# Graph attention: adjacency loaded in sixteen transfers of two steps instead of eight of four

**Trace summary.** The page is one execution under the profiler, slowest core; times in us unless marked ns, Lnnn a source line. Parts: engine busy times, 40 slices in busy tenths (PEclk is TensorE's granted clock), DMA queues, the critical chain, the costliest instruction groups (busy, mean ns, idle before and its releaser), DMA issues.

```text
span 241.0 us, 10416 instructions; the slowest of 8 cores (232.6 to 241.0 us)
## 1 busy us (share of the span) xinstructions
PE 188.3 (78%) x4574; PEld 179.2 (74%) x4574; DVE 213.0 (88%) x236; ACT 204.6 (85%) x349; POOL 194.7 (81%) x292
## 2 busy tenths in 40 slices
PE   5999877885749666798497676995999299999920
PEld 5599546774749666798497676995999299999920
DVE  1489889999999999999999994999999378999875
ACT  2289979999999999999999999999999999912040
POOL 3439999999999999999993999089999999992000
PEclk9988877999997995999979977999799779999985
DMA  6999999820297099203970990059408900001001
GB/s 98 264 319 235 74 79 82 78 27 3 22 88 69 3 83 73 29 3 30 86 68 3 87 86 10 4 46 91 46 5 65 105 12 3 5 3 49 3 4 44
DMA packets 4413, 14.95 MB, mean 62 GB/s; under 512 B 400, under 2 KB 1808, under 8 KB 3472
## 3 DMA queue, kind: packets, MB, share of 16 engines
q0 software_dynamic: 2064, 8.39, 41.3%
q1 hardware_dynamic: 2304, 5.90, 9.0%
HBM read 38.93 MB, written 0.52 MB: 164 GB/s over the span
## 4 chain that ended last, share of the span: by engine, by line
PE 39%; DVE 28%; issue 25%; POOL 4%; DMA 2%; SPq 0%; DVEq 0%; ACT 0%
PE psum L936 30%; DVE shared L647 10%; DVE G L725 5%; DVE G L720 4%; PE psum L870 4%; PE psum L854 3%; POOL kept L428 3%; DMA own_xT_sb<-own_xT 2%; DVE kept L639 2%; PE psum L845 2%; DVE x_part L663 1%; DVE kept L614 1%; DVE psum L712 1%; POOL wide_F L381 1%; DVE sum_F L737 1%
## 5 line engine op out<-in xcount | busy, mean ns | idle before, releaser
L505 ACT ACTIVATE kept<-s_rows,d_steep 128x512 uint8<-128x512 f32 x263 | 162.6, 724 | 0.0
L374 POOL TENSOR_SCALAR kept<-s_rows,d_steep 128x512 uint8<-128x512 f32 x185 | 124.5, 686 | 0.1
L936 PE MATMUL psum<-G,kept 128*128 128x66 f16 x2048 | 74.5, 199 | 17.6 <-issue 11.4
L936 PEld LDWEIGHTS psum<-G,kept 128*128 128x128 fp8e4 x2048 | 70.7, 101 | 18.8 <-issue 18.8
L936 PE MATMUL psum<-F,shared 128*128 128x66 f16 x2048 | 73.2, 198 | 9.3 <-issue 9.3
L639 DVE TENSOR_TENSOR kept<-psum,kept 128x2048 int32<-128x2048 int32 (+1 forms) x33 | 73.2, 2217 | 6.3 <-PE psum L870 6.3
L936 PEld LDWEIGHTS psum<-F,shared 128*128 128x128 fp8e4 x2048 | 70.5, 101 | 9.9 <-issue 9.8
L647 DVE TENSOR_TENSOR shared<-kept,psum 128x2048 int32<-128x2048 int32 (+1 forms) x33 | 73.2, 2219 | 0.6
L870 PE MATMUL psum<-identb,edge 128*128 128x128 bf16 x256 | 22.2, 236 | 10.3 <-DVE shared L647 6.1
L870 PEld LDWEIGHTS psum<-identb,edge 128*128 128x128 bf16 x256 | 16.8, 106 | 12.2 <-issue 6.3
L428 POOL TENSOR_SCALAR kept<-s_rows,d_steep 128x512 uint8<-128x512 f32 x30 | 20.2, 687 | 6.7 <-DVE s_rows L601 6.6
(11 more groups left out here) (96 smaller groups left out, 92.6 us busy)
## 6 DMA issues: line engine op xcount, KB each, us to landing
edge<-adj POOLq DMA_DIRECT2D x7, 1024.0 KB, 17.2
shared<-xT SPq DMA_DIRECT2D x7, 512.0 KB, 11.9
edge<-adj POOLq DMA_DIRECT2D x2, 512.0 KB, 19.9
shared<-xT SPq DMA_DIRECT2D x2, 256.0 KB, 5.5
own_xT_sb<-own_xT SPq DMA_DIRECT2D x2, 256.0 KB, 10.2
y<-own_x SPq DMA_DIRECT2D x1, 512.0 KB, 18.9
out<-y SPq DMA_DIRECT2D x1, 256.0 KB, 2.0
out<-y SPq DMA_DIRECT2D x2, 128.0 KB, 1.9
```

The source lines that it names most:

```text
L374: last = nc.gpsimd.tensor_scalar(to, s, 1.0, dd, ALU.mult, ALU.add)
L505: last = nc.scalar.activation(to, s, ACT.Relu, bias=dd)
L936: last = nc.tensor.matmul(acc[n][:, col:col + BC], masks[:, h, u, b * P:(b + 1) * P, e], values[:, q * QB + u * E + e, h].rearrange("p s c ...
```

**Timings so far.**

- time, median of 3 runs: 244.3 us (243.56 to 246.55)
- the profiled execution: its own time: 243.14 us
- its span, slowest core (core 6); all cores: 241.0 us; 232.6 to 241.0 us
- busy PE / DVE / ACT / POOL: 188.3 / 213.0 / 204.6 / 194.7 us
- ACT busy, 20 us stages from 60 to 200 us: 20.00 us in each
- ACT busy, 200 to 220 us; 220 to 241 us: 13.42 us; 2.73 us
- DVE busy, 120 to 140, 140 to 160, 160 to 180, 180 to 200, 200 to 220 us: 19.79, 16.06, 19.38, 14.12, 19.83 us
- DMA busy share in the same five stages: 0.61, 0.24, 0.56, 0.57, 0.02
- edge transfers (software queue): 2,064 packets, 8.39 MB, 41.3% of 16 engines' span
- instruction fetches (queue q8): 36 packets, 0.59 MB, 1.0%
- POOL waits for PE transposes ahead of an edge load: 11.1 us, 2 times

**Task.**

```python
def _L0_gnn_ref(h, adj, W, a):
    N, IN_DIM, OUT_DIM, K = (3072, 128, 32, 4)
    n = h.shape[0]                                   # 8192
    Wh = (h @ W.T).reshape(n, K, OUT_DIM).transpose(1, 0, 2)
    score_src = jnp.einsum('knd,kd->kn', Wh, a[:, :OUT_DIM])[:, :, None]
    score_dst = jnp.einsum('knd,kd->kn', Wh, a[:, OUT_DIM:])[:, None, :]
    e = jax.nn.leaky_relu(score_src + score_dst, 0.2)
    e = jnp.where((adj == 0)[None, :, :], -jnp.inf, e)
    alpha = jnp.nan_to_num(jax.nn.softmax(e, axis=-1), nan=0.0)
    h_prime = jnp.einsum('kij,kjd->kid', alpha, Wh)
    return h_prime.transpose(1, 0, 2).reshape(n, K * OUT_DIM)

x = _layernorm(x + _L0_gnn_ref(x, adj, L0_gnn_W, L0_gnn_a), axis=-1)
```

**Change tried.** The edges are cut in sixteen chunks of two steps, and the ring holds four of them, so that its bytes stay the same. The layout in memory is such that one row of one block of 128 rows is contiguous for one chunk: 1,024 bytes written, 4,096 read. Before, a partition's whole chunk was contiguous, 8,192 bytes written; only chunk 0, which came as two halves, had pieces of 1,024 bytes. The loads are issued behind other steps, two of them in place of one. In steps 16, 20, 24 and 28 ScalarE takes 8 tiles and GpSimd 8, in place of 9 and 7.

```diff
-CQ = 4
+CQ = 2
...
-    NC, NS, NL, NT = 2, 6, 4, 2
+    NC, NS, NL, NT = 4, 6, 4, 2
...
-    LOAD_AT = {2: 6, 3: 9, 4: 13, 5: 16, 6: 20, 7: 24}
+    LOAD_AT = {4: 5, 5: 7, 6: 9, 7: 11, 8: 13, 9: 15, 10: 16, 11: 18, 12: 20, 13: 22, 14: 24, 15: 26}
...
-        return 10 if k < QUADS else 9
+        return 10 if k < QUADS else 9 - (k % 4 == 0)
...
-                nc.gpsimd.dma_start(edge[:, c % NC], adj[c]).then_inc(edge_loaded[c % NC], 16)
+                nc.gpsimd.dma_start(edge[:, c % NC], adj[c].rearrange("b p e -> p b e")).then_inc(edge_loaded[c % NC], 16)
...
-            half = CHUNK // 2
-            nc.gpsimd.dma_start(edge[:, 0, :, 0:half], adj[0, :, :, 0:half]).then_inc(first_loaded, 16)
-            nc.gpsimd.dma_start(edge[:, 0, :, half:], adj[0, :, :, half:]).then_inc(edge_loaded[0], 16)
-            for c in range(1, NC):
+            for c in range(NC):
                 load_edges(c)
...
-                if k == 0:
-                    pe.wait_ge(first_loaded, 16)
-                elif k % CQ == 0 or k == CQ // 2:
+                if k % CQ == 0:
                     pe.wait_ge(edge_loaded[c % NC], 16 * (c // NC + 1))
...
-    adj = given("adj", [groups * quads // CQ, P, IB, CQ * QB * P], i32)
+    adj = given("adj", [groups * quads // CQ, IB, P, CQ * QB * P], i32)
...
-        edges = adj[rows].reshape(groups, IB, P, quads // CQ, CQ * QB * P).transpose(0, 3, 2, 1, 4)
+        edges = adj[rows].reshape(groups, IB, P, quads // CQ, CQ * QB * P).transpose(0, 3, 1, 2, 4)
```

More of the change, by code:

```diff
@@ L191, in gat_layernorm @@
         edge_loaded = [sem(f"edge_loaded{n}") for n in range(NC)]
-        first_loaded = sem("first_loaded")
         a_set = sem("a_set")
@@ L1003 @@
         rows = slice(c * own, (c + 1) * own)
-        edges = adj[rows].reshape(groups, IB, P, quads // CQ, CQ * QB * P).transpose(0, 3, 2, 1, 4)
+        edges = adj[rows].reshape(groups, IB, P, quads // CQ, CQ * QB * P).transpose(0, 3, 1, 2, 4)
         maps.append({"xT": xT, "own_xT": flat(x[rows].T), "own_x": flat(x[rows].reshape(own // P, P, d_in).transpose(1, 0, 2)),
-                     "adj": flat(edges).reshape(groups * quads // CQ, P, IB, CQ * QB * P), "params": params})
+                     "adj": flat(edges).reshape(groups * quads // CQ, IB, P, CQ * QB * P), "params": params})
     r = run_bass_kernel_spmd(nc, maps, core_ids=list(range(CORES)))
```

**Predicted.** The prediction took ScalarE, and behind it TensorE and VectorE delayed by TensorE's fetch stops, to set the second half's pace. It summed 244.3 - 7 = 237.3 us and predicted 237.5 us, range 231.5 to 244.5 us.

**Outcome.** New time over old: 1.0187, so slower.

The kernel after takes 248.24 us (median of 4 runs, 247.54 to 248.57), the kernel before 243.93 us in the runs taken beside it: a ratio of 1.0187, with a 95% interval of 1.0139 to 1.0234. It is slower, by 4.3 us. In some executions the cores of one die are slower whatever the kernel; medians contain such runs and ratios are meant without them, but with small packets alone (experiment 1) only one run of four was free of it, at 245.45 us, 0.9% above the median before. The profiled execution took 248.57 us, its longest core (core 1) spans 246.7 us; core 0 beside it spans 232.4 us.

The account below looks back on a forecast made before the run.

Parts of the forecast that it names:

- the side that had a chance of 0.07: Whole kernel: slower than the kernel before by over 2%, chance 0.07.
- What bounds: Second half: ScalarE's comparisons, then TensorE and VectorE ending some 16 us later; TensorE's instruction-fetch stops total 11.8 us.
- Packets of an eighth of the size let a fetch through sooner; about 7 of 11.8 us of stops come back: TensorE, second half: instruction fetches stand behind much less in smaller edge packets, giving back about 7 of 11.8 us.
- the term of -7 us: TensorE's fetch stops in the second half: the time expected back, taken off 244.3 us.
- ScalarE's four tiles don't count until TensorE has caught up: ScalarE, second half: giving up 4 tiles of 0.724 us ends it 2.9 us earlier, counting only once TensorE catches up.
- GpSimd has room for the additional issues: GpSimd, second half: its slack holds seven more load issues of about 0.6 us each.
- The other side: Edge loads: small packets dearer for DMA, queues busy nearly all the time, fetches late every step; about 250 us, chance 0.07.

Follow-up runs that it names:

- experiment 1: Kernel before with each later edge chunk issued as two halves at the same place, so all pieces have 1,024 bytes: 247.14 us, ratio 1.0141.

**Why the prediction was wrong.**

The measured 248.24 us (4.3 us over the 243.93 us of the kernel before) lie outside the range of 231.5 to 244.5 us, on the side that had a chance of 0.07. The main cause is where the new order puts the edge loads, with their packets of 1,024 bytes: with loads at 125, 131 and 142 us, in the stage in which TensorE should catch up, the stops in which TensorE waits for its own instructions grew there, between 105 and 155 us, from 5.1 to 8.0 us in the mean of the cores and from 7.8 to 12.4 us on the worst core. With the loads alone put back to their old places, packets still at 1,024 bytes, the ratio to the kernel before fell from 1.0187 [1.0139, 1.0234] to 1.0056 [1.0007, 1.0105], and the worst core to 7.9 us of stops.

Point by point:

- *What bounds.* That TensorE's stops cost time in the second half, that they are instruction fetches, and that the edge transfers cause them, was right. With no edge loads in flight behind about 137 us the kernel took 233.99 us, and no such stop was left behind 155 us. The stops counted on one core stand 127 or 511 matmuls apart, in step with the 16,384-byte packets of the instruction queue.
- *Packets of an eighth of the size let a fetch through sooner; about 7 of 11.8 us of stops come back.* This is the step that failed. It took the size of a packet for what a fetch waits behind. With small packets alone, in the old ring and at the old places, the stops from 105 us on summed to 12.8 us in the mean of the cores, against 12.6 us before, with one of 5.48 us, longer than the longest of 4.52 us in the kernel before; the kernel took 247.14 us (ratio 1.0141 [1.0049, 1.0234], from runs that scatter from 244.38 to 251.08 us). In the whole change the same sum rose to 15.0 us, and on the slowest core from 13.6 to 19.1 us: the term of -7 us came out as +5.5 us there, of the 5.7 us by which the span of that core grew.
- *What the prediction left out.* It treated the sixteen loads as the old traffic in smaller pieces and did not draw up at what times they would fly. Between 105 and 155 us the share of time in which the DMA engines were busy, in the mean of the cores, was 0.51 before and 0.71 after; it was 0.63 with the same small packets at the old places and 0.57 with packets of 4,096 bytes at the new ones, so both parts fill this stage. Over a longer stretch, from 120 to 200 us, the share says little: the faster kernel, small packets at the old places, has 0.69 there and the kernel after 0.66. Summed over all stages the stops even fell, from 19.9 to 16.9 us in the mean of the cores. But those that went away lay before 105 us (7.3 to 1.8 us), where VectorE, busy for 64.14 of 65 us before and after, sets the pace, and those that were added lay where TensorE does.
- *Which core pays.* The time is that of the slowest of eight cores, and the sum had no term for that. The new places raised the longer core of a pair and lowered the shorter (245.4 and 237.2 us, against 242.3 and 239.6 us with the same packets at the old places, in the mean of all recorded runs); the mean of the two, 241.3 against 240.9 us, hardly moved. The kernels with small packets all have means of 240.8 to 241.3 us, against 238.3 us before.
- *ScalarE's four tiles don't count until TensorE has caught up.* Nothing contradicts it: with the nine tiles put back the kernel took 247.83 us, ratio 1.0194 [1.0126, 1.0261], no different from the whole change. TensorE did not catch up; ScalarE even waited 3.7 us for it.
- *GpSimd has room for the additional issues.* They cost 0.81 us each, not the 0.6 us assumed, 12.9 us in all in the profiled execution. No run isolates them. They did not lengthen the stage before 105 us.
- *The other side.* The route named for a slower kernel, small packets dearer for the DMA engines and fetches late, was the right direction and close in size: 248 us against 250. But the queues were busy for 47.0% of the span in the mean of the cores, against 41.6% before, not nearly all the time, and before 105 us fetches were less often late. It did not have the places of the loads.

What stays open: sixteen transfers with packets of 4,096 bytes at the old places still had a ratio of 1.0071 [1.0033, 1.0109], for which no run shows the cause. With large packets the effect of the places is not separated (1.0106 against 1.0071, intervals overlapping); it is shown with small ones. The share of the packets at the new places is barely separated: 1.0187 with small and 1.0106 with large ones, with intervals that touch. Why the two cores of a pair come out so unequal was not tried, nor why a fetch starts late beside edge traffic of either packet size.

**What to carry to other kernels.**

When an engine with a long unrolled program stops with nothing to wait for, count its instructions between the stops and lay the packets of the instruction queue beside them; if they match, look at which transfers are in flight and when, before you cut them smaller. Look first for a stage in which the engine that fetches most has slack, and keep loads out of the one in which it must catch up; here the sum of its stops said little and the stage in which they lay said much. Read every core and not only the mean: a change that moves stops from one core of a pair to the other changes the time. A transfer schedule that is split more finely is also a new schedule: draw its times against the stages before you price it.

**What the runs showed of the hardware.**

- TensorE's instruction fetches cost this kernel much: with the edge loads of the last twelve steps left out it was 4.2% faster than the kernel before, and the stops behind 155 us were gone. On core 6 of the kernel before, fetches of 16,384 bytes needed 0.9 to 1.3 us of transfer, and in its stops matmuls went on 1.2 to 1.6 us after their end.
- In a stop of 4.34 us that began at 187.07 us the granted clock fell to 0.50 (1.2 GHz), where it was from 189.4 to 196.0 us, and 64 matmuls that otherwise took 2.09 us took 3.10 us.
- Packets of 1,024 bytes written (4,096 read) against 4,096 written raised the software queue's share of the span from 39.9% to 47.0%, in the mean of the cores, at the same bytes and the same places of issue, and the issue of such a load on GpSimd took 0.81 us instead of 0.60 us.
- The two cores of a pair (0 and 1, 2 and 3, ...) differ: 232.4 and 246.7 us in the kernel after, with 6.7 and 19.1 us of stops from 105 us on, 240.2 and 235.0 us before, and now one of them is the slower, now the other. With the late loads left out they were 230.8 and 230.3 us, so the difference goes with the edge traffic; with small packets at the old places, the same traffic at other times, it was at most 2.7 us in the profiled execution.
- The granted clock has a third value beside 1.0 and 0.5 of the 2.4 GHz: 0.81, at which 64 matmuls took 2.33 us instead of 2.09 us. The Trainium skill (TensorE: Matmul & The Clock Gate, Part 1) names a peak-current limit that puts a whole die at 13/16 of the clock; here it was seen on a pair of cores alone (0.828 and 0.815 on cores 2 and 3, with 0.950 and 0.921 on cores 0 and 1 of the same die), and the measurement decides. In this kernel it cost at most about 1 us.
